# Four edits to the attention phase of a one-core graph network: where its loads are issued and between which reads the mask blocks are turned

## The chip, the cores and the metric

The kernel runs on one core of one Trainium2 chip. The metric is the device time of one launch, in microseconds. Engines are named as in the profile: PE (TensorE matmuls), PEld (TensorE weight loads), DVE (VectorE), ACT (ScalarE), POOL (GpSimd) and SP (SyncE, which only issues DMAs here). A "q" behind the name is the engine's issuing side; SPq and ACTq rows are DMAs being issued.

## The reference, cut to what matters

Four layers over the same dense adjacency `adj` (4096 x 4096, f32, nearly all zeros). Only layer 0 is touched by the change:

```python
qkv = x @ Wqkv + bqkv                                    # x: 4096 x 256, 4 heads of 64
scores = einsum('hnd,hmd->hnm', q, k) * 64 ** -0.5 + graph_bias * adj
scores = where(adj_as_int == 0, -1e9, scores)            # adj is the bias and the mask
out = einsum('hnm,hmd->hnd', softmax(scores), v)
x = layernorm(x + out @ Wout + bout)
# layers 1 to 3: x = layernorm(x + GAT(x, adj)); ... + GCN(x, adj) W2 + b2; ... + relu(GCN(x, adj) W3)
```

Layers 1 to 3 need `adj` transposed as well. Layer 0 makes that transposed copy (`adjT`, in HBM) on the side.

## The kernel before, in words

Layer 0 (`layer0_attention`) walks over 16 chunks of 256 rows (c), and in each over 4 heads (h). A head of a chunk is a unit, and a unit has 8 beats: one beat is one piece of 128 rows by 1024 columns of scores. Four beats are a side, so a chunk has 8 sides, numbered 0 to 7; side 2h is the first half of head h and side 2h+1 its second. Within a side the beats are r = 0 to 3; (3, 2) below means side 3, r 2. Every engine runs its own program through the same sides in order, tied to the others by semaphores.

- PE, in each side: four times a score piece (L576, 12 beats ahead) and four times the transposing of finished probabilities (L589), in the order S0 T0 S1 T1 T2 S2 T3 S3; then the output projection of the unit before (L611, even sides) or the next q (L556, sides 3 and 7); last the aggregation with the values (L602), 32 matmul records. In side 3, ahead of T2, it also transposes the next chunk's x (L547), for which it waits until that x is in `at_xs`. The three PSUM places of two banks each pass round between S and T pieces: S1 takes the place of the S3 before it, T1 that of S0, and S2 that of S1, and each of them waits until DVE has read that earlier score piece.
- DVE, in each beat: it reads a score piece, adds the bias and keeps the row maximum (L873). Then, by tables, it does the side work: `BLOCKS_AT` says at which (side, r) how many blocks of `adj` (128 x 512) are turned in place in 32 x 32 squares (L893); `MAKE_BIAS` at which (side, r) the next chunk's bias is made from `adj` (L824, L835, L837) in sides 4 to 6; then the additions of the projected output (L911, even sides at r 3), the row sums, and the layer norm of the chunk before (statistics, then POOL's power L129, then normalise L135, then POOL's store L491, then `start_acc` L900, which starts the accumulator anew and so waits until that store has landed).
- SP: for each turned block b `store_block` issues four DMAs into `adjT` (L404) when DVE has turned it, then waits until the stores of block b-1 have landed, and loads block b+3 (L394) into the place of b-1 (4 places). That is done for the blocks of a step one step later (`store_turned`). The load of the next chunk's x (L471) waits for `start_acc`.
- ACT: the exponentials (L713), the copies of transposed probabilities (L722), of the output (L727), and the DMA issues of the values (L769, in halves of 512 KB) and of the next chunk's bias pieces (L327, 512 KB each, in sides 3 and 4, each after its old piece was read for the last time).
- POOL: makes the mask of six of the eight bias pieces of the next chunk (L499), ahead of DVE's L824.

All four programs are written out in source order; no planner reorders them. The last chunk loads no bias and turns at most one block.

Of the kernel before, what the change touches and what calls it, by code (L numbers as in the profile page):

```python
# [26 lines left out]
H = 4  # L27
HD = D // H
NT = N // P
# [119 lines left out]
def layer0_attention(nc, shared, x, adj, Wqkv, bqkv, Wout, bout, graph_bias, v_heads, value_stored, x1, x1_stored, adjT):  # L149
# [12 lines left out]
    CT = 2  # L162
    CN = CT * P
    CHUNKS = N // CN
    PIECE = 1024
# [7 lines left out]
    HALF_TILES = NT // 2  # L173
# [28 lines left out]
    BLOCKS_AT = {(0, 0): 1, (0, 2): 1, (1, 0): 1, (1, 2): 1, (2, 1): 1, (2, 2): 1, (2, 3): 1, (3, 0): 1, (3, 1): 1, (3, 2): 1, (4, 0): 1, (4, 2): 1, (5, 0): 1, (6, 3): 1, (7, 0): 1, (7, 1): 1, (7, 2): 1}  # L202
# [4 lines left out]
    with ExitStack() as ctx:  # L207
# [79 lines left out]
        value_loaded = [sp.sem(f"value_loaded{q}") for q in range(2)]  # L287
# [36 lines left out]

        def load_bias(eng, c, i):
            t, pp = piece_at(i)
            eng.dma_start(bias[:, t:t + 1, pp * PIECE:(pp + 1) * PIECE],  # L327
                           adj_tiles[:, bass.ds(c * CT + t, 1), pp * PIECE:(pp + 1) * PIECE])\
                .then_inc(adj_loaded[i], 16)
# [52 lines left out]
        def sync_program(sync, early):  # L382
            def load_values(h, q):
                sync.dma_start(values[:, 2 * q:2 * q + 2, :, :], v_heads[h][:, q * HALF_TILES:(q + 1) * HALF_TILES, :])\
                    .then_inc(value_loaded[q], 16)
# [35 lines left out]
            load_bias(sync, 0, 0)  # L421
            load_run(2)
            load_bias(sync, 0, 1)
# [6 lines left out]
            load_bias(sync, 0, 2)  # L430
            load_bias(sync, 0, 3)
# [4 lines left out]
            for u in range(RUN_PLACES, RUNS):  # L436
                load_run(u)
                load_bias(sync, 0, u)
            for q in range(2):
                for k in range(2):  # L440
                    sync.wait_ge(value_stored[k], 16 * H * 2 * (q + 1))
                load_values(0, q)
# [67 lines left out]
        def tensor_program(pe, early):  # L510
# [82 lines left out]
            def aggregate(c, h, q):  # L593
# [4 lines left out]
                pe.wait_ge(value_loaded[q // 2], 16 * (s + 1))  # L598
# [78 lines left out]
        def scalar_program(act):  # L677
# [63 lines left out]
            def next_bias(c, first, r, last):  # L741

                i = first + r - BIAS_LOAD
                if 0 <= i < BEATS and not last:
                    act.wait_ge(score_read, CHUNK_BEATS * c + (H - 1) * BEATS + i + 1)
                    load_bias(act, c + 1, i)

# [1284 lines left out]
```

## Time and profile before

| | |
|---|---|
| median of 3 runs | 3070.56 us (3062.25 to 3073.12) |
| the profiled execution: its time, its span | 3062.25 us, 3060.5 us |
| PE busy, PEld busy | 97%, 71% of the span |
| DVE, ACT, POOL busy | 69%, 62%, 25% |
| DMA queue q1 (SP), q10 (ACT) | 57.4%, 14.3% of 16 engines' span |
| chain that ended last | PE 68%, DMA 12%, DVE 10% |

The first two rows are the metric; the rest tell where to look. PE is close to always busy, so only time in which PE waits, or in which something stands between two of its operations, can be won or lost. Layer 0 takes about half of the span: its aggregations (L602) run from 105 to 1644 us.

### The profile page before, as it was taken

What the parts mean: (1) busy time and instruction counts of PE and PEld (TensorE: products, weight loads), DVE (VectorE), ACT (ScalarE), POOL (GpSimd) and SP (SyncE); (2) the same over time, 40 slices, a digit from 0 to 9 for tenths busy, and PEclk for the clock granted to TensorE, in tenths of its full rate; (3) what the DMA queues carried; (4) which work ended last, traced back from release to release, by engine and by line L of the source; (5) the groups of instructions that cost most, each with busy time, mean ns of one, the idle gap of its engine ahead of it and who ended that gap; (6) DMA issues with size and microseconds to landing.
All of it is one profiled execution on the core that took longest, in us unless ns stands there. A gap on an engine that the chain in (4) does not pass through costs nothing.

```text
span 3060.5 us, 45164 instructions
## 1 busy us (share of the span) xinstructions
PE 2960.7 (97%) x16612; PEld 2186.4 (71%) x16612; DVE 2099.5 (69%) x3607; ACT 1886.2 (62%) x2705; POOL 768.6 (25%) x454
## 2 busy tenths in 40 slices
PE   8999999999999999999998899999999999999998
PEld 5777777777777777777776555555558888788887
DVE  6777777777777777777666977777635546565464
ACT  4677677777777777777775677677663333433332
POOL 2123311333113321233210355555501011000000
PEclk9999999999999999999999999999999999999999
DMA  6788898889989898898947234334069998989882
GB/s 184 161 160 194 182 208 156 191 197 200 192 165 195 190 208 176 167 195 192 207 85 285 88 127 152 127 124 148 25 168 215 216 205 196 222 211 215 203 196 59
DMA packets 707436, 534.42 MB, mean 175 GB/s; under 512 B 563728, under 2 KB 603920, under 8 KB 690832
## 3 DMA queue, kind: packets, MB, share of 16 engines
q1 hardware_dynamic: 664896, 382.08, 57.4%
q10 hardware_dynamic: 35424, 128.99, 14.3%
q0 software_dynamic: 6896, 20.45, 2.3%
q8 instruction: 133, 2.18, 0.3%
q14 instruction: 87, 0.71, 0.1%
HBM read 443.29 MB, written 88.08 MB: 174 GB/s over the span
## 4 chain that ended last, share of the span: by engine, by line
PE 68%; DMA 12%; DVE 10%; issue 4%; SPq 4%; ACT 2%; POOL 1%; DVEq 0%; POOLq 0%; ACTq 0%
PE gl_four L1482 12%; PE at_o L602 9%; PE gl_quad L1535 7%; PE gl_quad L1537 7%; PE gl_quad L1536 7%; PE at_turn L576 7%; DMA adjT<-at_probs 6%; PE at_turn L589 5%; DMA at_probs<-in_adj 4%; PE at_score L576 3%; PE gl_quad L1465 3%; DVE at_probs L873 3%; SPq L404 3%; PE at_score L589 3%; DVE at_bias L824 2%
## 5 line engine op out<-in xcount | busy, mean ns | idle before, releaser
L713 ACT ACTIVATE at_probs<-at_probs,at_minus_max 128x1024 f32<-128x1024 f32 x512 | 581.6, 1139 | 9.7 <-DVE at_minus_max L878 8.7
L873 DVE CUSTOM_DVE_ANT_0 at_probs<-at_turn,at_bias 128x1024 f32<-128x1024 f32 x336 | 407.5, 1213 | 191.9 <-PE at_turn L576 186.4
L499 POOL TENSOR_SCALAR at_masked<-at_bias 128x512 bf16<-128x512 f32 x180 | 378.2, 2117 | 568.1 <-DMA at_bias<-in_adj 433.4
L722 ACT ACTIVATE at_pT<-at_turn 128x1024 f32<-128x1024 f32 x342 | 346.0, 1024 | 251.8 <-PE at_turn L589 251.6
L602 PE MATMUL at_o<-at_pT,at_values 128*64 128x256 f32 x4096 | 470.3, 382 | 0.0
L1482 PE MATMUL gl_four<-gl_early,gl_first_wh 128*128 128x512 f32 x1024 | 460.8, 593 | 5.8 <-ACT gl_early L1603 5.8
L1628 ACT ACTIVATE gl_split<-gl_units 128x1024 fp32r<-128x1024 f32 x256 | 263.8, 1055 | 278.6 <-PE gl_quad L1537 278.6
L576 PE MATMUL at_turn<-at_kT,at_q 128*128 128x512 f32 x1344 | 397.7, 418 | 23.4 <-DVE at_maxima L873 23.3
L1535 PE MATMUL gl_quad<-gl_split,gl_rows_hi 128*128 128x512 f32 x1024 | 402.3, 393 | 4.3 <-DVE gl_split L1816 4.2
L602 PEld LDWEIGHTS at_o<-at_pT,at_values 128*64 128x64 f32 x4096 | 282.6, 137 | 172.8 <-issue 43.3
L1537 PE MATMUL gl_quad<-gl_split,gl_rows_lo 128*128 128x512 f32 x1024 | 398.5, 389 | 0.0
L1536 PE MATMUL gl_quad<-gl_split,gl_rows_hi 128*128 128x512 f32 x1024 | 398.5, 389 | 0.0
L1816 DVE TENSOR_TENSOR gl_split<-gl_units,gl_split 128x1024 fp32r<-128x1024 f32 x256 | 306.2, 1221 | 116.4 <-ACT gl_split L1628 116.0
L589 PE MATMUL at_turn<-all_ident,at_probs 128*128 128x128 f32 x2736 | 351.6, 274 | 8.9 <-DVE at_maxima L873 6.4
L589 PEld LDWEIGHTS at_turn<-all_ident,at_probs 128*128 128x128 f32 x2736 | 316.0, 141 | 48.4 <-DVE at_maxima L873 12.3
L1482 PEld LDWEIGHTS gl_four<-gl_early,gl_first_wh 128*128 128x128 f32 x1024 | 184.6, 190 | 190.7 <-issue 184.1
L1178 POOL TENSOR_SCALAR gl_first_weights<-gl_first_weights 128x1024 f32<-128x1024 f32 x57 | 237.3, 4163 | 267.4 <-ACT gl_first_weights L1585 267.4
L576 PEld LDWEIGHTS at_turn<-at_kT,at_q 128*128 128x128 f32 x1344 | 228.4, 190 | 90.4 <-issue 31.4
L873 DVE CUSTOM_DVE_ANT_0 at_probs<-at_score,at_bias 128x1024 f32<-128x1024 f32 x176 | 213.6, 1214 | 103.1 <-PE at_score L576 100.2
L722 ACT ACTIVATE at_pT<-at_score 128x1024 f32<-128x1024 f32 x170 | 174.0, 1024 | 126.7 <-PE at_score L589 126.5
L893 DVE STREAM_TRANSPOSE at_probs<-at_probs 128x512 f32<-128x512 f32 x256 | 180.4, 705 | 81.9 <-DMA at_probs<-in_adj 81.5
L1603 ACT ACTIVATE gl_early<-gl_quad 128x1024 f32<-128x1024 f32 x128 | 130.9, 1023 | 155.8 <-PE gl_quad L1465 155.8
(135 smaller groups left out, 3873.5 us busy)
## 6 DMA issues: line engine op xcount, KB each, us to landing
gl_units<-adjT SPq DMA_DIRECT2D x512, 256.0 KB, 7.7
at_probs<-in_adj SPq DMA_DIRECT2D x256, 256.0 KB, 5.1
adjT<-at_probs SPq DMA_DIRECT2D x1024, 64.0 KB, 4.5
gl_first_weights<-in_adj SPq DMA_DIRECT2D x32, 2048.0 KB, 8.2
at_values<-v_heads ACTq DMA_DIRECT2D x126, 512.0 KB, 5.4
at_bias<-in_adj ACTq DMA_DIRECT2D x120, 512.0 KB, 6.7
gl_early<-x SPq DMA_DIRECT2D x160, 128.0 KB, 2.7
x<-gl_early POOLq DMA_DIRECT2D x64, 128.0 KB, 2.7
```

The lines of the kernel that those rows point to most:

```text
L499: pool.tensor_scalar(masked[:, g % MASKS, :], part, 0.0, MASKED / SCALE, ALU.is_equal, ALU.mult)\
L576: last = pe.matmul(place[:, at], q[:, q_place(h), part, t * P:(t + 1) * P], kT[:, h, col:col + BANK], start=part == 0, stop=part == 1)
L589: last = pe.transpose(place[:, a * CN + t * P:a * CN + (t + 1) * P], ring[:, place_in_ring(s, m // BEATS), t, m % BEATS * P:(m % BEATS + 1 ...
L602: last = pe.matmul(o_bank[side * HD:(side + 1) * HD, 0:CN], values[:, q, a, :], pT[:, slot, a % GROUP * CN:(a % GROUP + 1) * CN], start=q ...
L713: act.activation(part, part, ACT.Exp, bias=minus_max[:, k, t:t + 1], scale=1.0, accum_out=sums[:, k, t, pp:pp + 1]).then_inc(prob_ready, 1)
L722: act.activation(pT[:, j % PT_SLOTS, :], place[:], ACT.Copy).then_inc(pT_ready, 1)
L873: dve.tensor_tensor_reduce(out=ring[:, place_in_ring(u, pp), t, :], in0=place[:], in1=bias[:, t, at], scale=SCALE, scalar=LOWEST, op0=ALU. ...
L1482: last = pe.matmul(out_bank1[c % 2][half], wh[:, m * D + half * P:m * D + (half + 1) * P], pT[:, g % PT_RING, part * CN:(part + 1) * CN], ...
L1535: pe.matmul(out_bank3[r % 2][half], rows_hi[:, at], block_hi, start=first, stop=False)
L1536: pe.matmul(out_bank3[r % 2][half], rows_hi[:, at], block_lo, start=False, stop=False)
L1537: last = pe.matmul(out_bank3[r % 2][half], rows_lo[:, at], block_hi, start=False, stop=final)
L1816: dve.tensor_tensor(split3[:, slot, 1, :], tiles[:, n, part:part + 2 * CN], split3[:, slot, 0, :].bitcast(F32), ALU.subtract).then_inc(lo3 ...
```

## The change

It makes four edits, all in layer 0. (1) `BLOCKS_AT` is another table: the same 17 blocks a chunk, but at 10 places, none at r 0 or r 2 and none in sides 4 and 5. (2) The bias pieces of the next chunk are issued by SP, in sides 3 and 4, behind that step's block work, and no longer by ACT. (3) The values are loaded in quarters of 256 KB, each with its own semaphore. (4) The layer norm's statistics, its normalise and `start_acc` come later: from (0, 3), (1, 1) and (2, 0) to (1, 1), (1, 3) and (2, 1), and SP's load of the next x from (2, 1) to (2, 2).

```diff
-    HALF_TILES = NT // 2
-    BLOCKS_AT = {(0, 0): 1, (0, 2): 1, (1, 0): 1, (1, 2): 1, (2, 1): 1, (2, 2): 1, (2, 3): 1, (3, 0): 1, (3, 1): 1, (3, 2): 1, (4, 0): 1, (4, 2): 1, (5, 0): 1, (6, 3): 1, (7, 0): 1, (7, 1): 1, (7, 2): 1}
+    BLOCKS_AT = {(0, 1): 1, (0, 3): 2, (1, 3): 3, (2, 1): 1, (2, 3): 2, (3, 1): 1, (3, 3): 1, (6, 3): 2, (7, 1): 1, (7, 3): 3}
-        value_loaded = [sp.sem(f"value_loaded{q}") for q in range(2)]
+        value_loaded = [sp.sem(f"value_loaded{q}") for q in range(TWINS)]
...
# sync_program, body
-                        if h == 1 and half == 0 and r == 1:
+                        if h == 1 and half == 0 and r == 2:
                             sync.wait_ge(acc_start, CT * (c + 1))
                             sync.dma_start(xs[:], x_tiles[:, bass.ds((c + 1) * CT, CT), :]).then_inc(x_loaded, 16)
...
+                        if BIAS_LOAD <= at < BIAS_LOAD + BEATS:
+                            i = at - BIAS_LOAD
+                            sync.wait_ge(score_read, CHUNK_BEATS * c + (H - 1) * BEATS + i + 1)
+                            load_bias(c + 1, i)
...
# tensor_program, aggregate
-                pe.wait_ge(value_loaded[q // 2], 16 * (s + 1))
+                pe.wait_ge(value_loaded[q], 16 * (s + 1))
...
# scalar_program, body (the four next_bias calls go as well)
-                    if has_before if half == 0 else not (last and h == H - 1):
-                        q = 1 - half
-                        act.wait_ge(aggregated, TWINS * (s + half - 1) + 2 * (q + 1))
-                        act.dma_start(values[:, 2 * q:2 * q + 2, :, :],
-                                      v_heads[(h + half) % H][:, q * HALF_TILES:(q + 1) * HALF_TILES, :])\
-                           .then_inc(value_loaded[q], 16)
+                    for q in (2, 3) if half == 0 else (0, 1):
+                        if has_before if half == 0 else not (last and h == H - 1):
+                            act.wait_ge(aggregated, TWINS * (s + half - 1) + q + 1)
+                            at_q = slice(q * (NT // TWINS), (q + 1) * (NT // TWINS))
+                            act.dma_start(values[:, q, :, :], v_heads[(h + half) % H][:, at_q, :])\
+                               .then_inc(value_loaded[q], 16)
...
# vector_program, body
-                            if side == 1 and c:
-                                ln.normalise(dve, acc, c - 1)
-                        if r == 0 and side == 2:
-                            start_acc(c)
+                            if side == 1 and has_before and c:
+                                dve.wait_ge(acc_ready, s)
+                                ln.statistics(dve, acc, c - 1)
+                            if side == 2:
+                                start_acc(c)
...
-                            if side == 0 and c:
-                                dve.wait_ge(acc_ready, s)
-                                ln.statistics(dve, acc, c - 1)
+                            if side == 1 and c:
+                                ln.normalise(dve, acc, c - 1)
```

How the instructions move is seen on two engines. PE's order does not change. On DVE, this stood before in side 1, r 0 to the end of r 2, of a chunk after the first (ISA rows with two outputs are the score reads, L885 the row sums, L135 normalise):

```order
L873 ISA at_probs,at_maxima<-at_turn,at_bias 128x1024
L873 ISA at_maxima 128x1
L893 STREAM_TRANSPOSE at_probs<-at_probs 128x512
L873 ISA at_probs,at_maxima<-at_turn,at_bias 128x1024
L873 ISA at_maxima 128x1
L885 TENSOR_REDUCE at_sum_all<-at_sums 128x2
L887 RECIPROCAL at_inv_sum<-at_sum_all 128x2
L135 TENSOR_SCALAR at_acc<-at_acc,at_ln_small 128x256 x2
L873 ISA at_probs,at_maxima<-at_turn,at_bias 128x1024
L873 ISA at_maxima 128x1
L893 STREAM_TRANSPOSE at_probs<-at_probs 128x512
```

And this stands now from side 1, r 2 to side 2, r 1 (the changed kernel's line numbers: L865 the score read, L885 the turned block, L892 `start_acc`):

```order
L865 ISA at_probs,at_maxima<-at_turn,at_bias 128x1024
L865 ISA at_maxima 128x1
L865 ISA at_probs,at_maxima<-at_score,at_bias 128x1024
L865 ISA at_maxima 128x1
L135 TENSOR_SCALAR at_acc<-at_acc,at_ln_small 128x256 x2
L885 STREAM_TRANSPOSE at_probs<-at_probs 128x512 x3
L865 ISA at_probs,at_maxima<-at_turn,at_bias 128x1024
L865 ISA at_maxima 128x1
L865 ISA at_probs,at_maxima<-at_score,at_bias 128x1024
L865 ISA at_maxima 128x1
L892 TENSOR_TENSOR at_acc<-at_xs,at_bo 128x256 x2
L885 STREAM_TRANSPOSE at_probs<-at_probs 128x512
```

The two single blocks of side 1 are gone; three stand in a row at its end, behind normalise, and `start_acc` has moved one read later, with a block behind it.

On SP, this stood before around the load of the next x, in side 2:

```order
L404 DMA adjT<-at_probs 32x16x32 x4
L394 DMA at_probs<-in_adj 128x512
L471 DMA at_xs<-in_x 128x2x256
L404 DMA adjT<-at_probs 32x16x32 x4
L394 DMA at_probs<-in_adj 128x512
```

And this stands now, from the block of (2, 1) to that of (3, 3) (L403 the stores of a block, L393 a block's load, L470 the next x, L382 the bias pieces):

```order
L403 DMA adjT<-at_probs 32x16x32 x4
L393 DMA at_probs<-in_adj 128x512
L470 DMA at_xs<-in_x 128x2x256
L403 DMA adjT<-at_probs 32x16x32 x4
L393 DMA at_probs<-in_adj 128x512
L403 DMA adjT<-at_probs 32x16x32 x4
L393 DMA at_probs<-in_adj 128x512
L382 DMA at_bias<-in_adj 128x1024 x2
L403 DMA adjT<-at_probs 32x16x32 x4
L393 DMA at_probs<-in_adj 128x512
L382 DMA at_bias<-in_adj 128x1024 x2
L403 DMA adjT<-at_probs 32x16x32 x4
```

The block ahead of the x load is now that of (2, 1), one beat before it, where it was the last of side 1; and the bias pieces stand in the same row as the blocks.

## Rows read from the trace of the kernel before

**Rows 1.** The matmul timeline, L602 alone: start us, us, engine line op.

```profile
105.15 3.67 PE L602 MATMUL at_o<-at_pT,at_values 128*64 128x256 f32 x32
...
596.80 3.67 PE L602 MATMUL at_o<-at_pT,at_values 128*64 128x256 f32 x32
607.79 3.67 PE L602 MATMUL at_o<-at_pT,at_values 128*64 128x256 f32 x32
619.64 3.67 PE L602 MATMUL at_o<-at_pT,at_values 128*64 128x256 f32 x32
631.94 3.67 PE L602 MATMUL at_o<-at_pT,at_values 128*64 128x256 f32 x32
643.81 3.67 PE L602 MATMUL at_o<-at_pT,at_values 128*64 128x256 f32 x32
654.80 3.67 PE L602 MATMUL at_o<-at_pT,at_values 128*64 128x256 f32 x32
668.01 3.67 PE L602 MATMUL at_o<-at_pT,at_values 128*64 128x256 f32 x32
...
691.75 3.67 PE L602 MATMUL at_o<-at_pT,at_values 128*64 128x256 f32 x32
...
1567.91 3.67 PE L602 MATMUL at_o<-at_pT,at_values 128*64 128x256 f32 x32
```

**Rows 2.** Waits of PE from 109 to 1535 us: waiter, releaser: us, times, longest.

```profile
PE at_turn L576 <- DVE at_maxima L873: 21.7, 19, 2.5
PE at_score L576 <- DVE at_maxima L873: 9.1, 11, 1.7
```

**Rows 3.** Groups of DVE by form, 109 to 1535 us: busy, mean ns, idle before.

```profile
L893 DVE STREAM_TRANSPOSE at_probs<-at_probs 128x512 f32<-128x512 f32 x249 | 175.5, 705 | 81.7 <-DMA at_probs<-in_adj 81.3
```

**Rows 4.** DVE timeline, first reads of sides 1, 2 and 3 of chunk 5.

```profile
601.77 1.23 DVE L873 CUSTOM_DVE_ANT_0 at_probs<-at_turn,at_bias 128x1024 f32<-128x1024 f32 x1 [1.97 <-PE at_turn L576]
...
612.74 1.23 DVE L873 CUSTOM_DVE_ANT_0 at_probs<-at_turn,at_bias 128x1024 f32<-128x1024 f32 x1 [3.55 <-PE at_turn L576]
...
624.61 1.23 DVE L873 CUSTOM_DVE_ANT_0 at_probs<-at_score,at_bias 128x1024 f32<-128x1024 f32 x1 [2.62 <-PE at_score L576]
```

**Rows 5.** Timeline of SP's issues, sides 7 and 0, chunks 4 and 5.

```profile
584.81 2.20 SPq L404 DMA_DIRECT2D adjT<-at_probs  x4
587.69 1.21 SPq L394 DMA_DIRECT2D at_probs<-in_adj  x1
588.94 2.25 SPq L404 DMA_DIRECT2D adjT<-at_probs  x4
592.17 1.25 SPq L394 DMA_DIRECT2D at_probs<-in_adj  x1
593.46 2.86 SPq L404 DMA_DIRECT2D adjT<-at_probs  x4
```

**Rows 6.** DMA issues, 105 to 1640 us: KB each, median us to landing.

```profile
adjT<-at_probs SPq DMA_DIRECT2D x1020, 64.0 KB, 4.5
at_probs<-in_adj SPq DMA_DIRECT2D x252, 256.0 KB, 5.1
at_bias<-in_adj ACTq DMA_DIRECT2D x120, 512.0 KB, 6.7
at_xs<-in_x SPq DMA_DIRECT2D x30, 256.0 KB, 3.7
```

**Rows 7.** Timeline of side 3 to the start of side 4, chunk 5, several engines.

```profile
626.95 0.60 PE L547 MATMUL at_mixed<-all_ident,at_xs 128*128 128x128 f32 x4
...
627.15 0.34 ACTq L327 DMA_DIRECT2D at_bias<-in_adj  x1
...
633.86 5.71 POOL L499 TENSOR_SCALAR at_masked<-at_bias 128x512 bf16<-128x512 f32 x3 [27.09 <-DMA at_bias<-in_adj]
```

**Rows 8.** Page, DMA queues: packets, MB, share of 16 engines' span.

```profile
q10 hardware_dynamic: 35424, 128.99, 14.3%
```

**Rows 9.** DVE timeline, first bias of side 4, chunk 5.

```profile
639.78 1.41 DVE L824 SCALAR_TENSOR_TENSOR at_bias<-at_bias,at_gain,at_masked 128x512 f32<-128x512 f32 x2
```

More of the change, by code:

```diff
@@ L323, in x_loads @@
             return 16 * (2 * c + 1) if c == 0 or not first else 16 * 2 * c
[L325 to L329, printed above, removed]
         def is_first(c, h):
@@ L383, in load_values, with load_bias @@
             def load_values(h, q):
-                sync.dma_start(values[:, 2 * q:2 * q + 2, :, :], v_heads[h][:, q * HALF_TILES:(q + 1) * HALF_TILES, :])\
-                    .then_inc(value_loaded[q], 16)
+                at = slice(q * (NT // TWINS), (q + 1) * (NT // TWINS))
+                sync.dma_start(values[:, q, :, :], v_heads[h][:, at, :]).then_inc(value_loaded[q], 16)
+            def load_bias(c, i):
+                t, pp = piece_at(i)
+                sync.dma_start(bias[:, t:t + 1, pp * PIECE:(pp + 1) * PIECE],
+                               adj_tiles[:, bass.ds(c * CT + t, 1), pp * PIECE:(pp + 1) * PIECE])\
+                    .then_inc(adj_loaded[i], 16)
             def load_run(u):
@@ L420, in sync_program @@
             load_run(1)
-            load_bias(sync, 0, 0)
+            load_bias(0, 0)
             load_run(2)
-            load_bias(sync, 0, 1)
+            load_bias(0, 1)
             sync.dma_start(xs[:], x_tiles[:, 0:CT, :]).then_inc(x_loaded, 16)
@@ L429, in sync_program @@
             load_run(3)
-            load_bias(sync, 0, 2)
-            load_bias(sync, 0, 3)
+            load_bias(0, 2)
+            load_bias(0, 3)
             for copy in range(2):
@@ L437, in sync_program @@
                 load_run(u)
-                load_bias(sync, 0, u)
-            for q in range(2):
+                load_bias(0, u)
+            for q in range(TWINS):
                 for k in range(2):
-                    sync.wait_ge(value_stored[k], 16 * H * 2 * (q + 1))
+                    sync.wait_ge(value_stored[k], 16 * H * (q + 1))
                 load_values(0, q)
@@ L740, in scalar_program @@
                     keep_q(0, 0)
[L741 to L746, printed above, removed]
             for i in range(EXP_AHEAD - 1):
@@ L765, in body @@
                         keep_oT(s - 1)
-                    if has_before if half == 0 else not (last and h == H - 1):
-                        q = 1 - half
-                        act.wait_ge(aggregated, TWINS * (s + half - 1) + 2 * (q + 1))
-                        act.dma_start(values[:, 2 * q:2 * q + 2, :, :],
-                                      v_heads[(h + half) % H][:, q * HALF_TILES:(q + 1) * HALF_TILES, :])\
-                           .then_inc(value_loaded[q], 16)
+                    for q in (2, 3) if half == 0 else (0, 1):
[4 more added lines that the diff above has]
+                               .then_inc(value_loaded[q], 16)
                     keep_pT(s, j0, turn_place(G, 0), is_first(c, h))
@@ L774, in body @@
                     keep_pT(s, j0 + 1, turn_place(G, 1), is_first(c, h))
-                    next_bias(c, j0 + BEATS * h, 0, last)
                     if half == 1 and h == 1 and not last:
@@ L779, in body @@
                     keep_pT(s, j0 + 3, turn_place(G, 3), False)
-                    next_bias(c, j0 + BEATS * h, 1, last)
                     if half == 1 and h % 2 and not (last and h + 3 >= H):
@@ L784, in body @@
                         exps(r)
-                        if r > 1:
-                            next_bias(c, j0 + BEATS * h, r, last)
             chunks(act, body)
```

## The prediction

> **What bounds the kernel now.** I read the page first: PE is busy 97% of the span, so the question is what stands between its operations in layer 0. Second, the matmul timeline of one line, the aggregation L602, which ends each side. From the first one (side 0, chunk 0) at 105.15 to that of chunk 15 at 1567.91 there are 15 chunks in 1462.76 us, 97.52 us each [rows 1]. Chunk 5 took 691.75 - 596.80 = 94.95. In it the sides are 10.99 us (596.80 to 607.79), 11.85, 12.30, 11.87 (631.94 to 643.81), 10.99 (to 654.80), 13.21 (to 668.01) and 23.74 for two. Even sides carry a projection and are otherwise alike, so 13.21 against 11.87 is 1.34 us lost in side 6. A chunk in which PE waits for nothing takes 94.95 - 1.34 = 93.61; the mean is 3.91 above it: 1.34 in side 6 and 2.57 in places where chunk 5 was quick and others were not. That is 15 x 3.91 = 59 us, all that this phase has to give.
>
> Third, the waits of PE: nearly all are for DVE's score reads, 21.7 and 9.1 us [rows 2] (less than 59, since a late release costs more than the idle time shown). Fourth, what held DVE: it waited 81.3 us for the loads of the blocks it turns (L893), 81.3 / 15 = 5.4 a chunk, and a turn itself takes 0.705 us [rows 3]. So now, too, the blocks come late. Last, DVE's reserve: at the first reads of sides 1, 2 and 3 it had been idle 1.97, 3.55 and 2.62 us [rows 4]. That much may be laid into the end of a side before the next side's T1, which waits for S0's read, is late.
>
> **Where the blocks come from.** SP makes the pace. Its rows show the stores of successive blocks starting at 584.81, 588.94 and 593.46: 4.13 and 4.52 us apart, and the load of the third next block issued 2.88 and 3.23 us behind them [rows 5]. The load at 592.17 came 0.98 us after the four issues ended (588.94 + 2.25): it waited for the stores of the block before, begun at 584.81, so these took 7.4 us to land. Landing medians are 4.5 us for a single store and 5.1 for a block's load [rows 6]. In numbers: when DVE asks faster than SP delivers, a block costs 4.3 us, and block b+3 can be used 3.1 + 5.1 = 8.2 us after the stores of b begin. The friendlier end from the same rows: four issues end 2.1 us after the first [rows 5], the last starts near 1.6 and lands 4.5 later, 6.1 to 6.3; two blocks per (6.3 + 1.0 for the load's issue) is 3.7 us a block.
>
> **The change part by part.** *The table.* 17 blocks a chunk stay, so 17 x 0.705 = 12 us of DVE stay too. What moves is when they are asked for. No block stands at r 0 any more, where a wait hits the next read at once, and none in sides 4 and 5, where the bias is loaded and made. Against that, 16 of 17 blocks, from (6, 3) over (7, 1), three at (7, 3), (0, 1), two at (0, 3), three at (1, 3), (2, 1), two at (2, 3) to (3, 1), are asked for in about 52 us: 3.5 us from one to the next on average, in bunches of up to three, and only three are loaded ahead. I lay it out with 0 at the first of the three of (7, 3); distances are side lengths [rows 1] and places in a side, good to half a us:
>
> (7, 3) at 0; (0, 1) at 5; (0, 3) at 11; (1, 3) at 22; (2, 1) at 28; (2, 3) at 34; (3, 1) at 40.
>
> The three of (7, 3) are stored from 0.7, 5.0 and 9.3, then every 4.3. So the block for (0, 1) is usable at 8.9 (4 us late), the second of (0, 3) at 17.5 against 11.4 (6.1), the third of (1, 3) at 30.4 against 23.1 (7.3), the second of (2, 3) at 43.3 against 34.3 (9.0). Taking DVE's reserve off, 1.97 in side 1, 3.55 less two more turns (1.4) less normalise (about a turn) in side 2, 2.62 less one turn (0.7) in side 3, PE must be late by about 4, then 5.9, then 7.1 us in all; these do not add, since each delay gives SP the time as well. At the friendly pace with 6.3 to land (loads usable about 7.9 after) the same chain, with every delay passed on, leaves 1.5 and 0.5, 2.0 together.
>
> *Next x.* SP's load for L547 now stands behind the block of (2, 1). Before, PE's L547 came at 626.95 with nothing ahead to wait for [rows 7]. Now the load is issued when SP is through with (2, 1): at 43 on the clock above, landing 3.7 us later [rows 6], 46.7. The aggregation that ends side 2 is over at 619.64 + 3.67 = 623.31 [rows 1], so L547 is wanted 3.6 us into side 3, at 38.9: 7.8 late at the slow pace, so 0.7 beyond the 7.1 above; 1.6 beyond the 2.0 at the friendly one. PE waits here directly, with T2, S2, T3, S3 behind it. Delay a chunk: 3.6 to 7.8.
>
> *Layer norm.* About 2.5 us of DVE work moves by 2 to 4 beats. Store (POOL) to `start_acc` now has one side less two beats, about 5.5 us beside a landing of some 5 (the class of 4.5 to 5.1 in [rows 6]): 0 to 1 us, inside the delay above, since behind it DVE waits for the block anyway.
>
> *Bias on SP.* ACT loses eight issues of 0.34 us [rows 7] and the waits ahead of them; it idles elsewhere, so 0. First mask: loaded from 627.15, begun at 633.86, two halves of 1.9 us (5.71 / 3) done at 637.7 [rows 7], used by DVE at 639.78 [rows 9]: 2.1 us of reserve. SP will issue that piece behind the blocks of (2, 3), 5 to 9 us later than now, less the 3.6 to 7.8 that PE itself is late: 0 to 3 over, and DVE has no turns left in side 4 to add to it. I take 0 and keep 3.
> The Trainium skill (Trainium Kernel Development and Optimization, Key Constraints) says that DMAs of SP, ACT and POOL run on the same 16 engines, and that issuing from several engines saves only issue time. By it this edit costs 8 x 0.34 = 2.7 us of SP a chunk and nothing more; the place in SP's order is what I price instead.
>
> *Quarters of the values.* PE never waited for values in these rows. One issue more a side on ACT, at a place where it waits for PE: 0. The bytes stay, the packets double: 126 loads x 128 = 16,128 more. A q10 packet now takes 0.143 x 16 x 3060.5 / 35424 = 198 ns [rows 8]. Between 0 (half the size, half the time) and 16,128 x 0.198 / 16 = 200 us of all engines. It is read traffic under a busy phase; I take 0 on the path and keep the rest as a rival.
>
> *What goes.* The 2.57 us of sides 4 and 5: no block is left there. Side 6's 1.34 stays: its bias work is untouched, and a second turn at (6, 3) falls at its end. Three turns behind the q work of (7, 3) are 2.1 against about 1.8 of reserve: 0.3 new.
>
> **The sum.** New delay a chunk: (3.6 to 7.8) + 1.34 + 0.3 = 5.2 to 9.4 against 3.91: +1.3 to +5.5, times 15: +20 to +83. I take 3.2, as the pace in a bunch should lie between the medians and the rows of a busy side: +48. Profiled execution 3062.25 (1.75 beyond its span): 3110. The median of the runs lies 8.3 above that execution, so 3118 as the runs will show it. Layers 1 to 3 are not touched.
>
> **The rivals.** *Blocks arrive in time: faster.* If landings in a phase without bias traffic are short, the table does what its places suggest and the 2.57 us go: 15 x (2.57 - 0.3) = 34 less, 3036. For it: DVE's waits now fall where the bias loads run; reserves of 2 to 3.5 us stand where the bunches go. Against: the rows of SP above are from sides 7 and 0, without bias, and still 4.3 us a block. It decides from a pace under about 3.4 us a block, below the mean distance of 3.5.
> A rule speaks for it: the Trainium skill (DMA: Bandwidth & Descriptors, Anatomy of one DMA) fits 2.0 us + bytes / 436e3 for a DMA, on GpSimd's path, 2.6 us for 256 KB as an estimate. By that a block would be usable 5.7 us after its stores begin, and this rival would hold; the trace has 5.1 for the load, so I go by the trace.
>
> *It cancels.* 3.9 lost as before, 3062 to 3080: a pace near 3.5.
>
> *The DMA engines become the bound.* A quarter of the 200 us for packets on the path besides the 48: 3168. For it: DVE already waits for loads of blocks in it. Against: PE waits for no value now.
>
> *The first bias is late.* 3 us a chunk in side 4 on top, 45: 3163. For it: only 2.1 us of reserve. Against: PE's own delay hides it.
>
> **How the numbers follow.** Forecast 0.62, faster 0.16, cancels 0.11, DMA 0.06, bias 0.05. A measurement of this kernel tells about 0.5% from nothing, that is 3055 to 3086. Faster takes most of its rival, 0.15; the same takes the cancelling case and the low edge of the forecast, 0.14; slower the rest, 0.71. The forecast's own range is 3090 to 3153; to hold 8 in 10 I go down to 3042, short of the faster case, and up to 3180, past the two dearer ones.
>
> **What would show it.** Right: DVE's waits for block loads (L893's successor) grow from 81 to over 150 us and stand at (0, 1), (0, 3), (1, 3) and (2, 3); sides 1 to 3 of the L602 timeline become longer than 11 to 12.3 and sides 4 and 5 fall to 11.87 and 10.99; PE waits ahead of L547 for a DMA. Wrong: sides 0 to 3 as long as now, with stores of successive blocks under 3.5 us apart. A longer side 4 with DVE waiting for POOL would be the bias; longer q10 packets and value loads ahead of L602 the DMA case.

## The result: 3182.69 us, slower by 3.7%

The changed kernel takes 3182.69 us against 3068.68 us for the kernel before, the medians of the runs made together; the ratio is 1.037, 95% interval 1.0343 to 1.0397. One of the changed kernel's four runs took 6838.51 us for a reason that nothing here shows; it is left out of the ratio, and the other three are 3180.02 to 3185.33 us. The forecast was slower, 3118 us, with a range to 3180. The direction held; the size was 48 us where it is 114, by the profiled executions 3181.8 - 3062.25 = 119.6.

First the page of the kernel after, its first two engines and its part on the queues (busy us, share of the span, instructions):

```profile
span 3180.1 us, 45294 instructions
PE 2997.9 (94%) x16612; PEld 2212.2 (70%) x16612; DVE 2115.4 (67%) x3607; ACT 1893.3 (60%) x2705; POOL 764.6 (24%) x454
...
q10 hardware_dynamic: 36288, 66.08, 8.6%
```

PE executes the same 16612 matmul records and is busy for 2997.9 us where it was 2960.7: 37 us more for the same work, a thing the forecast did not hold. The rest of the 120 is idle time. The q10 row has 66.08 MB where it had 128.99 [rows 8]: the bias pieces have left that queue.

Next the matmul timeline of the line that ends each side (L605 now, L602 before), chunk 5, side 0 to side 0 of the next, as in [rows 1]:

```profile
633.77 3.67 PE L605 MATMUL at_o<-at_pT,at_values 128*64 128x256 f32 x32
644.75 3.67 PE L605 MATMUL at_o<-at_pT,at_values 128*64 128x256 f32 x32
656.80 3.67 PE L605 MATMUL at_o<-at_pT,at_values 128*64 128x256 f32 x32
675.14 3.67 PE L605 MATMUL at_o<-at_pT,at_values 128*64 128x256 f32 x32
687.01 3.67 PE L605 MATMUL at_o<-at_pT,at_values 128*64 128x256 f32 x32
698.00 3.67 PE L605 MATMUL at_o<-at_pT,at_values 128*64 128x256 f32 x32
711.00 3.67 PE L605 MATMUL at_o<-at_pT,at_values 128*64 128x256 f32 x32
722.86 3.67 PE L605 MATMUL at_o<-at_pT,at_values 128*64 128x256 f32 x32
```

Side 3 takes 675.14 - 656.80 = 18.34 us; it took 12.30. Sides 4 and 5 take 11.87 and 10.99, which is their time without a wait, and side 6 still 13.00. The side before these, side 0, took 633.77 - 617.83 = 15.94 (the row at 617.83 stands in the close-up of side 0 below), against 11.87. The side times over the whole phase, worked out from all 128 rows of this kind in each trace (means over 15 chunks: without the last one, which does little of the side work, and for side 0 without the first; excess over the side without a wait). Side times given further down are such means too, where no rows or chunk are named:

| side | 0 | 1 | 2 | 3 | 4 | 5 | 6 | 7 | a chunk |
|---|---|---|---|---|---|---|---|---|---|
| before | 0 | 0 | 0 | 0 | 1.4 | 1.2 | 1.3 | 0 | 3.9 |
| after | 3.3 | 0.2 | 0.5 | 6.5 | 0 | 0 | 1.3 | 0 | 11.8 |

11.8 - 3.9 = 7.9, times 15 is 119 us: the whole loss stands in layer 0. Sides 0 and 3 lose 9.8 us a chunk, sides 1 and 2 another 0.7, and sides 4 and 5 give 2.6 back.

The waits of the kernel after, over the whole span (who waited for whom: us in total, times, longest):

```profile
DVE at_probs L885 <- DMA at_probs<-in_adj: 206.6, 99, 5.4
PE at_turn L592 <- DVE at_maxima L865: 53.6, 24, 4.6
PE at_mixed L550 <- DMA at_xs<-in_x: 28.6, 14, 4.1
```

DVE's wait for the loads of its blocks grew from the 81 us of [rows 3] to 207, and PE now waits 14 times for the next x, which it never did.

Side 0 in close-up: the timeline of the changed kernel from the end of side 7 of chunk 4, engines DVE, PE and SPq (rows of other engines left out):

```profile
616.93 2.18 SPq L403 DMA_DIRECT2D adjT<-at_probs  x4
...
617.83 3.67 PE L605 MATMUL at_o<-at_pT,at_values 128*64 128x256 f32 x32
...
619.60 1.47 SPq L393 DMA_DIRECT2D at_probs<-in_adj  x1
...
620.96 1.30 DVE L885 STREAM_TRANSPOSE at_probs<-at_probs 128x512 f32<-128x512 f32 x2
...
621.70 2.13 SPq L403 DMA_DIRECT2D adjT<-at_probs  x4
...
624.63 0.71 DVE L885 STREAM_TRANSPOSE at_probs<-at_probs 128x512 f32<-128x512 f32 x1 [2.36 <-DMA at_probs<-in_adj]
625.37 1.23 DVE L865 CUSTOM_DVE_ANT_0 at_probs<-at_score,at_bias 128x1024 f32<-128x1024 f32 x1
625.77 2.17 SPq L403 DMA_DIRECT2D adjT<-at_probs  x4
...
626.66 1.09 PE L592 MATMUL at_score<-all_ident,at_probs 128*128 128x128 f32 x8 [2.23 <-DVE at_maxima L865]
...
628.74 2.06 PE L579 MATMUL at_turn<-at_kT,at_q 128*128 128x512 f32 x4
```

Two of the three blocks of (7, 3) are turned at once; the third was issued at 619.60 and is there at 624.6. So DVE begins side 0's first read at 625.37, and PE's T1 waits 2.23 us for it. Then the second thing: the next score piece takes 2.06 us, where such a piece takes 1.17.

Side 3 of chunk 5, in the same view:

```profile
662.76 0.71 DVE L885 STREAM_TRANSPOSE at_probs<-at_probs 128x512 f32<-128x512 f32 x1 [2.03 <-DMA at_probs<-in_adj]
663.36 0.43 SPq L470 DMA_DIRECT2D at_xs<-in_x  x1
...
664.65 1.09 PE L592 MATMUL at_score<-all_ident,at_probs 128*128 128x128 f32 x8 [1.26 <-DVE at_maxima L865]
...
668.51 0.66 PE L550 MATMUL at_mixed<-all_ident,at_xs 128*128 128x128 f32 x4 [2.76 <-DMA at_xs<-in_x]
...
670.52 2.03 PE L579 MATMUL at_turn<-at_kT,at_q 128*128 128x512 f32 x4
```

T1 waits for a late first read (a block was late), then L550 waits for x, issued at 663.36, and again the next score piece takes 2.03 us. The granted clock in that stretch and in the one of side 0 (stretch, us, busy of each engine, PEclk, DMA share, GB/s):

```profile
669.00:672.40 3.40, 3.40 (x15) 2.91 (x14) 0.00 (x0) 1.62 (x2) 0.00 (x0) 0.50 0.87 150
628.00:631.40 3.40, 3.40 (x14) 2.91 (x13) 1.17 (x2) 1.84 (x2) 0.00 (x0) 0.50 0.93 151
```

0.50 is the lower of the two levels, 1.2 GHz. In side 0 the clock fell at about 628.0, 1.3 us after PE's idle time of 2.23 us had ended; in side 3 it fell at about 669.0, half a microsecond after the one of 2.76 us. The stretch from the first aggregation of layer 0 to that of the last chunk, before and after:

```profile
105.15:1567.91 1462.76, 1423.80 (x10021) 1098.41 (x10021) 1098.16 (x2062) 1071.67 (x1577) 399.43 (x208) 1.00 0.88 186
104.92:1686.69 1581.77, 1459.65 (x10022) 1124.08 (x10021) 1114.11 (x2062) 1078.60 (x1577) 395.41 (x208) 0.97 0.83 172
```

PE's busy time grows by 1459.65 - 1423.80 = 36 us there while the granted clock goes from 1.00 to 0.97. So the additional busy time comes from matmuls at the lower clock in layer 0.

### The profile page after: what moved, and what is told of

Its sections match the earlier page's. It is cut to its first block, busy times and chain, and to the rows that moved or that the text cites. A ratio compares the mean times of both kernels' runs of the same rounds, so it can differ in the third digit from the quotient of the medians.

```text
span 3180.1 us, 45294 instructions
## 1 busy us (share of the span) xinstructions
PE 2997.9 (94%) x16612; PEld 2212.2 (70%) x16612; DVE 2115.4 (67%) x3607; ACT 1893.3 (60%) x2705; POOL 764.6 (24%) x454
## 3 DMA queue, kind: packets, MB, share of 16 engines
q10 hardware_dynamic: 36288, 66.08, 8.6%
## 4 chain that ended last, share of the span: by engine, by line
PE 60%; DMA 13%; DVE 12%; SPq 7%; issue 5%; ACT 2%; POOL 1%; DVEq 0%; POOLq 0%; ACTq 0%
PE gl_four L1474 11%; PE gl_quad L1527 7%; PE gl_quad L1528 7%; PE gl_quad L1529 7%; PE at_o L605 5%; DMA adjT<-at_probs 5%; PE at_turn L579 5%; SPq L403 5%; PE at_turn L592 5%; DVE at_probs L865 4%; DMA at_probs<-in_adj 4%; PE gl_quad L1457 3%; PE at_score L579 3%; DVE at_bias L816 2%; PE at_score L592 2%
## 5 line engine op out<-in xcount | busy, mean ns | idle before, releaser
L865 DVE CUSTOM_DVE_ANT_0 at_probs<-at_turn,at_bias 128x1024 f32<-128x1024 f32 x336 | 409.0, 1220 | 164.2 <-PE at_turn L579 158.3
L605 PE MATMUL at_o<-at_pT,at_values 128*64 128x256 f32 x4096 | 470.3, 382 | 0.0
L592 PE MATMUL at_turn<-all_ident,at_probs 128*128 128x128 f32 x2736 | 366.8, 281 | 56.0 <-DVE at_maxima L865 53.6
L605 PEld LDWEIGHTS at_o<-at_pT,at_values 128*64 128x64 f32 x4096 | 282.5, 137 | 172.8 <-issue 43.2
L592 PEld LDWEIGHTS at_turn<-all_ident,at_probs 128*128 128x128 f32 x2736 | 327.0, 145 | 101.9 <-DVE at_maxima L865 68.5
L885 DVE STREAM_TRANSPOSE at_probs<-at_probs 128x512 f32<-128x512 f32 x256 | 175.5, 700 | 207.7 <-DMA at_probs<-in_adj 206.6
L865 DVE CUSTOM_DVE_ANT_0 at_probs<-at_score,at_bias 128x1024 f32<-128x1024 f32 x176 | 214.7, 1220 | 90.1 <-PE at_score L579 87.0
L1527 PEld LDWEIGHTS gl_quad<-gl_split,gl_rows_hi 128*128 128x128 f32 x1024 | 192.3, 188 | 46.6 <-DVE gl_split L1808 6.8
```

The source lines that it names most:

```text
L592: last = pe.transpose(place[:, a * CN + t * P:a * CN + (t + 1) * P], ring[:, place_in_ring(s, m // BEATS), t, m % BEATS * P:(m % BEATS + 1 ...
L605: last = pe.matmul(o_bank[side * HD:(side + 1) * HD, 0:CN], values[:, q, a, :], pT[:, slot, a % GROUP * CN:(a % GROUP + 1) * CN], start=q ...
L865: dve.tensor_tensor_reduce(out=ring[:, place_in_ring(u, pp), t, :], in0=place[:], in1=bias[:, t, at], scale=SCALE, scalar=LOWEST, op0=ALU. ...
L1527: pe.matmul(out_bank3[r % 2][half], rows_hi[:, at], block_hi, start=first, stop=False)
```

## The experiments

**Each edit alone.** Which of the four edits costs what? Four kernels, each against the kernel before.

The table alone:

```diff
-    BLOCKS_AT = {(0, 0): 1, (0, 2): 1, (1, 0): 1, ...
+    BLOCKS_AT = {(0, 1): 1, (0, 3): 2, (1, 3): 3, (2, 1): 1, (2, 3): 2, (3, 1): 1, (3, 3): 1, (6, 3): 2, (7, 1): 1, (7, 3): 3}
```

> The kernel before with the new BLOCKS_AT alone. Theory P (pace of SP's block loop): the bunches at r 3 outrun the loads, so nearly the whole of the 114 us should be here: 3150 to 3180, DVE waiting 180 to 220 us for block loads against 81.3, sides 0 and 3 longest, sides 4 and 5 at 11.87 and 10.99, and PE's x (L547) late in side 3. Theory D (DMA engines and queue: quarters of the values and bias pieces on SP's row are what slows the block loads): the table alone gives 3040 to 3090, since the traffic is as before.

Measured: 3126.89 us, ratio 1.0189 (1.0147 to 1.0232). It is the largest single edit, but only half of the loss. Its side 0 takes 17.1 us, its side 3 13.2, and sides 4 and 5 come near 11.87 and 10.99 as forecast. DVE waits for blocks as long as in the full change:

```profile
DVE at_probs L893 <- DMA at_probs<-in_adj: 213.1, 100, 5.4
```

Theory D, which wanted the time at 3040 to 3090, fails. Theory P has the waits right and misses twice: the time is below its 3150 to 3180, and PE does not wait for x at all. Nearly all that the table costs stands in side 0, 5.2 us a chunk; sides 1 to 3 together grow by 1.2.

The other three edits, without the table:

```diff
# the changed kernel
-    BLOCKS_AT = {(0, 1): 1, (0, 3): 2, (1, 3): 3, ...
+    BLOCKS_AT = {(0, 0): 1, (0, 2): 1, (1, 0): 1, ...
```

> The changed kernel with the old BLOCKS_AT: bias on SP, quarters of the values and the later layer norm without the new table. Theory P: 3065 to 3100; the late x and the bias pieces in SP's row cost at most 2 us a chunk. Theory D: 3120 to 3180, with block waits in sides 3 to 5 well above those of before.

Measured: 3093.87 us, 1.0073 (1.0047 to 1.01), as theory P had it. 1.89% and 0.73% make 2.6%, not 3.7%: nearly a third of the loss exists only when the table meets the others.

The bias on SP's row alone:

```diff
# sync_program, after the x loads of the step
+                        if BIAS_LOAD <= at < BIAS_LOAD + BEATS:
+                            i = at - BIAS_LOAD
+                            sync.wait_ge(score_read, CHUNK_BEATS * c + (H - 1) * BEATS + i + 1)
+                            load_bias(sync, c + 1, i)
# scalar_program: the next_bias calls removed
```

> The kernel before with the bias pieces issued by SP alone. Theory P: 3065 to 3090: the old table still has six blocks in sides 3 to 5, each a little later behind the bias pieces. Theory D: 3090 to 3130.

Measured: 3057.96 us, 0.9966 (0.9949 to 0.9982): faster, which neither theory had. Its waits, over layer 0:

```profile
DVE at_probs L893 <- DMA at_probs<-in_adj: 64.3, 48, 3.1
DVE at_bias L824 <- POOL at_masked L503: 31.6, 44, 1.8
```

DVE waits less for blocks (64 against 81 us), and sides 4 and 5 fall to 12.0 and 11.2. But now the masks are late, a wait that did not exist, and side 6 grows from 13.1 to 14.6. An edit with a gain and a loss inside it, used below.

The values in quarters alone:

```diff
-        value_loaded = [sp.sem(f"value_loaded{q}") for q in range(2)]
+        value_loaded = [sp.sem(f"value_loaded{q}") for q in range(TWINS)]
# and each load of two quarters split into two loads of one
```

> The kernel before with the values in quarters alone. Theory P: within 10 us of before, 3060 to 3080. Theory D: 16,128 more packets slow the block loads that DVE waits for: 3085 to 3120, with the block loads' landing above 5.1 us.

Measured: 3070.27 us, 0.9995 (0.9975 to 1.0014): nothing. The profiled execution does show DVE waiting longer for blocks:

```profile
DVE at_probs L893 <- DMA at_probs<-in_adj: 101.2, 63, 4.1
```

but the times of ten runs lie where before's do. Its profiled execution took 3075.22 us and that of the kernel before 3062.25, with equal medians; so a wait read from one trace can differ by some 20 us between two kernels that are equally fast. The rival of the DMA engines as the bound falls with this for the old table. For the new one it falls with the kernel further down that has the layer norm taken back: table, bias on SP and quarters together take 3131.35 us there, the table alone 3126.89.

**The later layer norm**, alone and taken back:

```diff
# SP, load of the next x
-                        if h == 1 and half == 0 and r == 1:
+                        if h == 1 and half == 0 and r == 2:
```

DVE's part is edit (4) of the change: statistics from (0, 3) to (1, 1), normalise from (1, 1) to (1, 3), `start_acc` from (2, 0) to (2, 1).

> The kernel before with only the layer norm, start_acc and the load of the next x moved as in the change. The x load then stands one step later on SP, behind a block of (2, 1) that comes without a bunch ahead of it. Theory P: 3065 to 3085, PE's L547 waiting at most 1 us a chunk. A rival (the norm and start_acc themselves hold up DVE's reads, whatever the table): 3090 to 3120, with DVE waiting for the store of x ahead of start_acc.

Measured: 3093.24 us, 1.0066 (1.0043 to 1.009). More than theory P allowed, and not by the rival's mechanism: no wait for the store of x shows in DVE's waits. DVE waits 120 us for blocks against 81, and side 4 grows, 15.5 against 13.3. How the later x load delays the blocks of sides 3 and 4 was not settled.

The reverse, on the changed kernel:

> The changed kernel with the layer norm, start_acc and the x load back at the places of before. The x load is then ahead of the block of (2, 1), so PE's 28.6 us of waiting for x should shrink to under 10 and the time by 15 to 50 us (3130 to 3165). If x was only masked by the block waits behind it, the time stays within 8 us of 3182.

Measured: 3131.35 us, 1.0209 (1.017 to 1.0248): 51 us won back, where the edit alone had cost 22. Side 3 falls from 18.8 to 13.5, and PE's wait for x is gone. This is the part that exists only together with the table. In the trace of the changed kernel SP comes to the x load with a backlog: in chunk 5 the third block of (1, 3) was turned by 650.13 and its stores begin at 655.78; those of the block of (2, 1) follow at 658.74, and then the x load at 663.36.

**The backlog's reserve or its pace.**

```diff
# the changed kernel, store_turned and the first loads
-            for b in range(3):
+            for b in range(2):
                 load_block(b)
...
-                    if b + 3 < BLOCKS:
-                        wait(sync, block_stored[(b + 3) % BLOCK_PLACES], 16 * SQUARES * ((b + 3) // BLOCK_PLACES))
-                        load_block(b + 3)
+                    if b + 2 < BLOCKS:
+                        wait(sync, block_stored[(b + 2) % BLOCK_PLACES], 16 * SQUARES * ((b + 2) // BLOCK_PLACES))
+                        load_block(b + 2)
```

> The changed kernel with blocks loaded two ahead and not three, so that a load waits for the stores of two blocks back and not of the block before: SP's loop gets a pace near 3.2 us a block in a bunch, at the price of one block less in reserve. If the wait for the last stores sets the pace and the pace sets the time, it is faster than 3182 by 20 to 60 us in spite of the smaller reserve. If the reserve (how many are loaded when a bunch begins) is what counts, it is slower, 3200 to 3260.

Measured: 3304.06 us, 1.0764 (1.0741 to 1.0788), beyond even the slower expectation. Sides 0 and 2 take 21.5 and 20.7 us. Its SP rows:

```profile
653.89 2.11 SPq L403 DMA_DIRECT2D adjT<-at_probs  x4
656.05 1.80 SPq L393 DMA_DIRECT2D at_probs<-in_adj  x1
657.89 2.10 SPq L403 DMA_DIRECT2D adjT<-at_probs  x4
660.04 1.42 SPq L393 DMA_DIRECT2D at_probs<-in_adj  x1
662.31 1.94 SPq L403 DMA_DIRECT2D adjT<-at_probs  x4
```

A load now follows its stores at once (2.16 us after the first instead of 2.9 to 3.2), yet blocks still pass 4.0 and 4.4 us apart. In the first pair the issues alone fill the time: 2.11 us for the four stores and 1.80 for the load. So it is SP's issuing, and not the landing of the stores before, that keeps this pace. What counts in a bunch is how many blocks lie ready when it begins: with one fewer, the time grows by 121 us. More than three loaded ahead was not tried; it needs a fifth place of 2 KB a partition.

**The stall itself, made on purpose.** What does one wait of PE cost?

```diff
# the kernel before, SP
-                        if h == 1 and half == 0 and r == 1:
+                        if h == 1 and half == 1 and r == 0:
                             sync.wait_ge(acc_start, CT * (c + 1))
+                            sync.wait_ge(score_read, CHUNK_BEATS * c + SIDE * side + AHEAD + 1)
```

> The kernel before with one stall of PE made on purpose in each chunk but the last: the load of the next x is issued only after the first read of side 3, so L547 waits 3 to 5 us for it, 15 times. Theory C (after such a stall PE's granted clock falls to half for a few us, which costs as much again as it saves in none): the time grows by the waits and about 1.7 us each more, 70 to 100 us in all, and the granted clock falls from 0.994 to 0.985 or less. Rival (a stall costs its own length and no more): 45 to 75 us and the clock stays at 0.99 or above.

Measured: 3166.08 us, 1.0311 (1.0291 to 1.0332). The matmul timeline around one such stall, with the wait, and then the stretch view (PEclk is third from the end):

```profile
662.25 1.08 PE L548 MATMUL at_mixed<-all_ident,at_xs 128*128 128x128 f32 x4 [5.46 <-DMA at_xs<-in_x]
663.13 1.91 PE L590 MATMUL at_turn<-all_ident,at_probs 128*128 128x128 f32 x8
664.69 2.05 PE L577 MATMUL at_turn<-at_kT,at_q 128*128 128x512 f32 x4
...
667.60 1.17 PE L577 MATMUL at_turn<-at_kT,at_q 128*128 128x512 f32 x4
```

```profile
660.20:667.00 6.80, 4.75 (x19) 4.29 (x20) 0.11 (x1) 1.62 (x2) 3.07 (x2) 0.50 0.96 212
```

The same score piece takes 2.05 us at the clock of 0.50 and 1.17 after it. The wait sums to 109.6 us in 15 stalls, 7.3 each, more than expected; side 3 takes 21.85 us, 9.55 over its 12.30, so each stall costs 2.2 us beyond its own wait (0.7 to 3.0 in single chunks). The mean granted clock is 0.975 against 0.994. The time grew by 95 us, less than the waits alone, so the total does not decide between the two theories; side 3 and the clock do, and they speak for theory C. Between the profiled executions the time grew by 103 us and not by 15 x 9.55 = 143, because sides 4 and 5 lost their waits in exchange: DVE's wait for blocks fell to 15.5 us, as the stall gives SP time to catch up.

**The third block of (7, 3).** The forecast had no term for it:

```diff
# the changed kernel
-    BLOCKS_AT = {..., (3, 3): 1, (6, 3): 2, (7, 1): 1, (7, 3): 3}
+    BLOCKS_AT = {..., (3, 3): 1, (4, 3): 1, (6, 3): 2, (7, 1): 1, (7, 3): 2}
```

> The changed kernel with one of the three blocks of (7, 3) moved to (4, 3). The forecast had left out that the third block of (7, 3) is itself late; side 0 took 15.2 us against 11.87. If that block is the cause, side 0 falls to 12 to 13 us and the time by 25 to 50 us, to 3132 to 3157, with part of it given back in side 3 where the pace catches up. If the whole chain merely shifts (a late block is late wherever it is asked for), side 3 takes over what side 0 gives and the time stays at 3170 to 3190.

Measured: 3130.25 us, 1.0188 (1.0163 to 1.0214), 52 us faster than the change. Side 0 is at 11.87 again (603.66 to 615.53 in the rows of its matmul timeline, the last of side 7 and that of side 0), side 3 as long as ever:

```profile
603.66 3.67 PE L605 MATMUL at_o<-at_pT,at_values 128*64 128x256 f32 x32
615.53 3.67 PE L605 MATMUL at_o<-at_pT,at_values 128*64 128x256 f32 x32
...
638.57 3.67 PE L605 MATMUL at_o<-at_pT,at_values 128*64 128x256 f32 x32
657.26 3.67 PE L605 MATMUL at_o<-at_pT,at_values 128*64 128x256 f32 x32
```

One block of 17, asked for elsewhere, is worth 52 us, and nothing of it is given back in side 3 (657.26 - 638.57 = 18.69).

**Side 3: the order on SP, or start_acc.** First the x load swapped ahead of the block work of its step:

```diff
+                        if h == 1 and half == 0 and r == 2 and not last:
+                            sync.wait_ge(acc_start, CT * (c + 1))
+                            sync.dma_start(xs[:], x_tiles[:, bass.ds((c + 1) * CT, CT), :]).then_inc(x_loaded, 16)
                         if r:
                             store_turned(c, side, r - 1)
```

> The changed kernel with one thing swapped on SP: at (2, 2) the load of the next x is issued ahead of the stores and the load of the block of (2, 1), not behind them. If the place behind the block is what makes side 3 take 18.3 us, PE's 28.6 us of waiting for x fall under 8 and the time by 25 to 50 us, 3132 to 3157, about what the layer norm's return gave (3131). If the late norm itself (start_acc at (2, 1), the store of x before it) does it, the gain is under 10 us.

Measured: 3168.62 us, 1.0309 (1.0275 to 1.0344): 14 us, between the two expectations. PE's wait for x is gone from the trace, and side 3 falls only from 18.8 to 16.5, because PE now waits there for DVE. So the place of the x load behind the block is worth 14 of the 51 us. SP's issues now stand in the same order as in the kernel with the layer norm taken back, which is 37 us faster; those 37 must come from DVE's part, `start_acc` or the norm.

Then statistics and normalise back, `start_acc` and the x load left late:

```diff
# the changed kernel with the norm taken back, from there
-                        if h == 1 and half == 0 and r == 1:
+                        if h == 1 and half == 0 and r == 2:
-                        if r == 0 and side == 2:
+                        if r == 1 and side == 2:
                             start_acc(c)
```

> The changed kernel with statistics and normalise back at (0, 3) and (1, 1), while start_acc stays at (2, 1) and the x load at (2, 2). If the place of the x load behind the block of (2, 1) (with start_acc at the crowded end of that beat) is what makes side 3 long, nothing is won: 3165 to 3185, and L547's successor still waits for x about 28 us. If it is the 2 us of norm work moved into side 1 ahead of three turns, side 3 falls below 15 us and the time to 3130 to 3150.

Measured: 3186.55 us, 1.0364 (1.0344 to 1.0385): nothing won, PE waits 31.2 us for x. So it is the place of `start_acc` with the x load behind it, one beat, and not the norm's work. `start_acc` late with the x load early was not run on its own. In none of these traces does SP wait for `start_acc` ahead of the x load, so how the later `start_acc` makes side 3 long stays open.

**Both suspects out.**

> The changed kernel with both suspects taken out: one block of (7, 3) moved to (4, 3), and the layer norm, start_acc and the x load back at the places of before. If the two causes are separate (each gave about 52 us alone), the time is 3182 - 104 = 3078, within 15 us, side 0 at 11.9 and side 3 under 13.5. If they share one backlog of SP, it stays above 3100.

Measured: 3087.39 us, 1.0039 (1.0022 to 1.0056), 9 us above the 3078 named and inside the 15 allowed. Side 0 is at 11.87, side 3 at 13.9, a little over the 13.5 named. The two causes are separate and together hold 1.037 - 1.0039 = 3.3 of the 3.7%.

**Towards a better kernel.** Two tries from the kernel before with bias on SP. A table without bunches:

```diff
+    BLOCKS_AT = {(0, 1): 1, (0, 2): 1, (0, 3): 1, (1, 1): 1, (1, 2): 1, (1, 3): 1, (2, 1): 1, (2, 2): 1, (2, 3): 1, (3, 1): 1, (3, 2): 1, (4, 0): 1, (5, 0): 1, (6, 3): 2, (7, 1): 1, (7, 3): 1}
```

> The kernel before with bias on SP and a table without bunches over two and with no block at (4, 2): (6, 3) two, then one at a time at r 1 to 3 of sides 7 to 3, (4, 0) and (5, 0). Mean distance 4.1 us, about SP's pace. If the wait for blocks in sides 4 and 5 and the late masks of side 6 are what is left, it beats 3058: 3030 to 3055. If sides 0 to 3 are then too dense, they grow and it is 3060 to 3090.

Measured: 3063.21 us, 0.9972 (0.9953 to 0.9991), no faster than bias on SP alone. The time is in the second range but not for its reason: sides 0 to 5 are close to their time without waits, and side 6 takes 15.6. The waits moved once more, to the masks.

And the four pieces of side 4 ahead of that step's block work:

```diff
+                        if side > 3 and BIAS_LOAD <= at < BIAS_LOAD + BEATS and not last:
+                            i = at - BIAS_LOAD
+                            sync.wait_ge(score_read, CHUNK_BEATS * c + (H - 1) * BEATS + i + 1)
+                            load_bias(sync, c + 1, i)
                         if r:
                             store_turned(c, side, r - 1)
```

> The kernel before with bias on SP, the four pieces of side 4 issued ahead of that step's block work and not behind it. With bias on SP side 6 takes 14.2 us against 13.2, DVE waiting 31.6 us for POOL's masks, which wait for pieces that stand behind blocks in SP's row. If that order is the cause, side 6 returns to 13.2 and the time falls by 10 to 20 us from 3058; the blocks of side 4 come later in exchange, which can eat it.

Measured: 3035.84 us, 0.9882 (0.9854 to 0.9911): 1.2% faster than before, 22 us under bias on SP alone, the fastest kernel here, and 147 us under the changed one. Side 6 takes 13.7 us, not quite its 13.1 of before. Its waits over layer 0:

```profile
DVE at_probs L897 <- DMA at_probs<-in_adj: 71.4, 52, 3.6
DVE at_bias L828 <- POOL at_masked L507: 11.9, 21, 0.8
```

The wait for masks fell from 31.6 to 11.9 us at 7 more for blocks.

## Why the prediction was right or wrong, by its own steps

**What bounds the phase**: right. Sides 4 and 5 lost their waits, side 6 kept its 1.3 us, and the loss is DVE waiting for blocks, 207 us where over 150 was named.

**SP's pace**: the size right, the reason only in part. 4.3 us a block was taken; the stores above that start at 621.70 and 625.77 are 4.1 apart, and loads land in about 5. But SP waits for the landing of earlier stores only 58.5 us in 101 times, 0.6 each, in layer 0 of the changed kernel; most of the pace is SP's own issuing, and the kernel with two loaded ahead, which has none of these waits, is no quicker in a bunch.

**The step that failed: the three turns of (7, 3), priced 0.3 us a chunk.** The 0.3 is DVE's time for three turns against its reserve. That the third of these blocks would not be loaded in time is in no term; the list of late blocks begins at (0, 1). The same chain, begun at the bunch of (6, 3), gives it. That bunch is a side of 11.87 us ahead, so its first block is stored from about -11.2 on that clock, and the third of (7, 3) is usable at -11.2 + 2 x 4.3 + 8.2 = 5.6, or at 4.1 by the friendly pace, where it is asked for at 1.4. In the rows of side 0 it was there at 624.63 - 620.96 = 3.7, 2.4 us late. Measured, side 0 is 3.3 us longer, the wait and the slow matmuls behind it together: 15 x (3.3 - 0.3) = 45 us were missing. The kernel with that block elsewhere gave 52.

**Bunches and next x, 3.6 to 7.8, of which 5.5 was taken**: the sum came out inside, by luck. Sides 1 to 3 measured 0.2 + 0.5 + 6.5 = 7.2: 15 x 1.7 = 25 us more than taken, and 48 + 45 + 25 = 118 is the loss between the profiled executions. The two parts of the sum were both wrong. The bunches were to make PE late by 2.0 to 7.1, about 4 of it in side 1 already at the slow pace; side 1 lost 0.2, and sides 1 to 3 together lose 1.2 with the table alone and 2.3 with table, bias and quarters. The x load was priced at 0.7 to 1.6 beyond the bunches; with it and `start_acc` back in place and the table kept, sides 1 to 3 lose 7.2 - 2.3 = 4.9 less. One term was too large and the other too small.

**Missing as a step: the clock.** The working counted waits alone. 37 of the 120 us are matmuls at half the clock near those waits; they are inside the side times just given.

**Bias on SP, taken at 0**: right for the changed kernel, where DVE waits 0.7 us in all for masks. Alone, on the kernel before, it is a gain of 11 us, and its late masks were seen in part (a reserve of 2.1 us), but side 6, not side 4, paid for them. The Trainium skill (Trainium Kernel Development and Optimization, Key Constraints), named in the forecast, says that issuing from several engines saves only issue time. The measurement differs and decides for this kernel: the gain of 11 us has an interval, 0.9949 to 0.9982, that leaves out 1, and four of these loads ahead of SP's block work gave 22 more. That it comes from DVE's wait for block loads, 81 to 64 us, is likely and not shown: by one trace each, and two equally fast kernels differ as much above.

**Quarters at 0, norm work hidden**: quarters yes. Alone they add 18,144 packets to q10, not 16,128, and raise its share from 14.3 to 15.9%: 0.159 x 3073.5 - 0.143 x 3060.5 = 51 us of all engines, within the 0 to 200 named, and none of it on the path. The norm work itself yes (taken back alone it won nothing), its place no: `start_acc` and the x load behind it cost 22 us alone with the norm's work, and 51 with the table.

**The rivals**: the faster one would have needed blocks that are usable after 5.7 us. Its rule was that of the Trainium skill (DMA: Bandwidth & Descriptors, Anatomy of one DMA), 2.0 us + bytes / 436e3 on GpSimd's path, an estimate of 2.6 us for a block. The trace does not agree for these loads, which SP issues: they landed in 4.9 us in the median. The DMA engines are not the bound, by the two comparisons under the quarters. The range ended at 3180, 3 us short; the missing term alone would have moved the forecast to about 3163.

## What to carry to other kernels

A prefetch loop has two numbers, its pace and the count that lies ready, and a table that asks in bunches is judged by both: follow the chain block by block from the first bunch on, the one that looks harmless too; here one block of 17 asked for beyond the ready count was worth 52 us. Price an edit that moves a load and the operation that it waits for together with the others, not alone: one beat for `start_acc` and the load of x was worth 51 us behind the bunches, and at most 22 without them. A sum that fits does not show that its terms do. And a wait of TensorE is to be priced with what the clock takes after it.

## What the runs showed of the hardware that was not expected

PE's granted clock went to 0.50 near idle times of 2.2 to 5.5 us, in kernels in which PE was 94% busy or more. In the changed kernel it fell 0.5 and 1.3 us after the idle time had ended, in the kernel with one stall a chunk while PE was still idle. There each stall cost 2.2 us beyond its wait. The Trainium skill (TensorE: Matmul & The Clock Gate, Part 1) tells of these two levels, 1.2 and 2.4 GHz. The trace agrees: the same four matmuls took 2.05 us at 0.50 and 1.17 at full clock.

The size of a load hardly told in its landing. Quarters of 256 KB landed in 5.2 us in the median, where the halves of 512 KB took 5.4, while the bias pieces, of 512 KB too, took 6.7 [rows 6]. The row of the kernel with quarters, then that of the kernel before:

```profile
at_values<-v_heads ACTq DMA_DIRECT2D x250, 256.0 KB, 5.2
at_values<-v_heads ACTq DMA_DIRECT2D x126, 512.0 KB, 5.4
```
